# Attention over sorted edges: one group's work spread over three pipeline steps

## What was changed

Step i of the stage now scores group i, takes the maxima of group i-1 and sums group i-2; before, scores and maxima of group g and sums of group g-1 shared a step. Scores, turned records and node-change flags get three slots. GpSimd gathers two tiles as soon as the old sums of the same two tiles are done, and ScalarE builds one-hots in halves. The flags come from a matmul with a matrix that subtracts the neighbour's node number, scaled by ScalarE on its way out of PSUM, instead of two VectorE instructions. Adding the key term and multiplying by the query are now one function, called pair by pair. ScalarE's order in a step is: the second half of group i's one-hots, turned maxima, turned one-hots and records, six parts of group i+2, the first half for group i+1, the decay of old sums, flags, and the exponentials of group i-1. The stage's table of blocks shares memory with the third slot of the gathers. The diff is cut; ... stands for lines left out, removed lines of the steps among them.

```diff
-            nc.gpsimd.memset(blank[:, :, LOC:LOC + 1], -1.0).then_inc(padded, 1)
+            nc.gpsimd.memset(blank[:, :, LOC:LOC + 1], float(2 * P - 1)).then_inc(padded, 1)
...
-    recT = k.sb("recT", [K6, G, P], BF16)
+    recT = k.sb("recT", [K6, 3, G, P], BF16)
+    step_back = k.sb("step_back", [P, P])
...
-    locT = k.sb("locT", [P, 3, P])
-    fresh = k.sb("fresh", [P, P + 1])
-    drop = k.sb("drop", [P, P])
+    drop = k.sb("drop", [P, 3, P + 1])
...
-    compat = k.sb("compat", [P, G, H])
+    compat = k.sb("compat", [P, 3, G, H])
...
+    lent = kv[:, 2].rearrange("p t n -> p (t n)").bitcast(I32)
+    tile_block = lent[:, 0:TPP * P]
+    lifted = lent[0:1, TPP * P:TPP * P + ST // 4]
+    LENT = 3
...
-    gathered = [k.sem(f"gathered{s}") for s in range(3)]
+    gathered = [[k.sem(f"gathered{s}_{z}") for z in range(2)] for s in range(3)]
...
             def load_records(turn):
-                need(sp, compat_ready, turn.g - 2)
+                need(sp, pair_keyed, 4 * (turn.g - 2))
                 sp.dma_start(rec[:, turn.slot], rec_dram[bass.ds(turn.g * (G * P), G * P), :].rearrange("(p t) w -> p t w", t=G)).then_inc(rec_in[turn.slot], 16)
...
             def gather(turn, inside):
                 pool.wait_ge(rec_in[turn.slot], 16 * turn.used)
                 pool.sem_inc(pool_turn)
-                if not (isinstance(turn.g, int) and turn.g < 3):
-                    pool.wait_ge(tile_summed, G * (turn.g - 2))
+                if isinstance(turn.g, int) and turn.g == LENT - 1:
+                    pool.wait_ge(packing, 10)
                     pool.sem_inc(pool_turn)
-                for t in range(G):
-                    nc.gpsimd.indirect_dma_start(kv[:, turn.slot, t, 0:DH + DIM], None, kv_dram[:, :],
-                                                 bass.IndirectOffsetOnAxis(ap=rec[:, turn.slot, t, DST:DST + 1].bitcast(I32), axis=0)).then_inc(gathered[turn.slot], 16)
+                for u in range(G // 2):
+                    if not (isinstance(turn.g, int) and turn.g < 3):
+                        pool.wait_ge(tile_summed, G * (turn.g - 3) + 2 * u + 2)
+                        pool.sem_inc(pool_turn)
+                    for t in (2 * u, 2 * u + 1):
+                        nc.gpsimd.indirect_dma_start(kv[:, turn.slot, t, 0:DH + DIM], None, kv_dram[:, :],
+                                                     bass.IndirectOffsetOnAxis(ap=rec[:, turn.slot, t, DST:DST + 1].bitcast(I32), axis=0)).then_inc(gathered[turn.slot][u // 2], 16)
             walk(pool, 0, GROUPS - 1, GROUPS, gather)
...
+            def half_hot(turn, z):
+                need(act, tile_summed, G * (turn.g - 3) + 4 * z + 4)
+                for t in range(4 * z, 4 * z + 4):
                     nc.scalar.activation(hot[:, turn.slot, t], c["row"][:, :], ACT.Abs, bias=rec[:, turn.slot, t, LOC:LOC + 1], scale=-1.0).then_inc(distance, 1)
...
+                act.wait_ge(distance, 4 * (2 * turn.g + z + 1))
+                half = hot[:, turn.slot, 4 * z:4 * z + 4]
+                nc.scalar.activation(half, half, ACT.Relu, bias=1.0, scale=-1.0).then_inc(hot_built, 1)
+            def keep_turned_hot(turn, z):
...
+            nc.vector.memset(step_back[:, 0:1], 0.0).then_inc(cleared, 1)
+            nc.vector.tensor_tensor(step_back[:, 1:], c["ident"][:, 0:P - 1], c["ident"][:, 1:], ALU.subtract).then_inc(cleared, 1)
...
+            def score(turn, u):
                 keys = kv[:, turn.slot, 2 * u:2 * u + 2, 0:DH]
+                if u % 2 == 0:
+                    dve.wait_ge(gathered[turn.slot][u // 2], 64 * turn.used)
                 dve.wait_ge(pair_ready, 4 * turn.g + u + 1)
                 nc.vector.tensor_tensor(keys, keys, qk_ps[u % 2][:, :, DH:], ALU.add).then_inc(pair_keyed, 1)
...
                 dve.wait_ge(pair_keyed, 4 * turn.g + u + 1)
                 nc.vector.tensor_tensor(keys, keys, qk_ps[u % 2][:, :, 0:DH], ALU.mult).then_inc(pair_used, 1)
...
             def step(turn, inside):
...
+                i, m, s = turn, turn.after(-1), turn.after(-2)
+                if inside(-2):
+                    block_of = packed_blocks(dve, packed, s.g)
                     old = sums[:, bass.ds(block_of[0], 1), :]
                     values, weight = old[:, :, 0:DIM].rearrange("p a (h d) -> p (a h) d", h=H), old[:, :, DIM:].rearrange("p a h -> p (a h)")
...
+                    dve.wait_ge(keep_ready, s.g + 1)
+                    need(dve, tile_added, G * s.g)
                     nc.vector.tensor_tensor(values, values, spread(keep[:, :], DV), ALU.mult).then_inc(scaled, 1)
                     nc.vector.tensor_tensor(weight, weight, keep[:, :], ALU.mult).then_inc(scaled, 1)
...
+                    dve.wait_ge(exp_done, s.g + 1)
+                    weigh(s, 0)
+                if inside(-1):
+                    dve.wait_ge(compat_turned, m.g + 1)
+                    nc.vector.tensor_tensor_scan(run[:, :], drop[:, m.slot, 0:P], turn_ps[:, 1], -FAR, ALU.add, ALU.max).then_inc(run_ready, 1)
+                    need(dve, maximum_taken, m.g)
+                    nc.vector.tensor_scalar(drops[:, :, 1:G + 1], over(new_block[:, bass.ds(m.g * G, G)], H), 1.0, None, ALU.mult).then_inc(maximum_step, 1)
+                    nc.vector.tensor_scalar(found[:, :, 0:1], maxima[:, :, G:G + 1], 1.0, None, ALU.mult).then_inc(maximum_step, 1)
+                    dve.wait_ge(run_ready, m.g + 1)
+                    nc.vector.scalar_tensor_tensor(lasts[:, :], drop[:, m.slot, 1:P + 1], 0.0, run[:, :], ALU.is_lt, ALU.mult).then_inc(lasts_ready, 1)
+                if inside(-2):
+                    for u in range(1, 4):
+                        weigh(s, u)
+                    dve.wait_ge(scaled, 2 * s.g + 2)
+                    add(s, block_of, 0)
+                    add(s, block_of, 1)
                 if inside(0):
...
+                    score(i, 0)
+                if inside(-2):
+                    add(s, block_of, 2)
                 if inside(-1):
...
+                    dve.wait_ge(tops_ready, m.g + 1)
+                    nc.vector.tensor_scalar(absent[:, :], tops[:, :, H], 0.5, -FAR, ALU.is_lt, ALU.mult).then_inc(maximum_step, 1)
+                    dve.wait_ge(maximum_step, 5 * m.g + 3)
+                    nc.vector.tensor_tensor(found[:, :, 1:].rearrange("p h t -> p t h"), tops[:, :, 0:H], spread(absent[:, :], H), ALU.add).then_inc(maximum_step, 1)
+                if inside(-2):
+                    add(s, block_of, 3)
+                if inside(-1):
+                    dve.wait_ge(maximum_step, 5 * m.g + 4)
+                    nc.vector.tensor_tensor_scan(forward[:, :], drop_row[:, 0:ROWS], found_row[:, :], -FAR, ALU.add, ALU.max).then_inc(maximum_step, 1)
+                    dve.wait_ge(maximum_step, 5 * m.g + 5)
+                    nc.vector.tensor_tensor_scan(maxima_row[:, ::-1], drop_row[:, ROWS:0:-1], forward[:, ::-1], -FAR, ALU.add, ALU.max).then_inc(maximum_taken, 1)
+                    dve.wait_ge(maximum_taken, m.g + 1)
+                    nc.vector.tensor_tensor(fall[:, :], found[:, :, 0], maxima[:, :, 0], ALU.subtract).then_inc(fall_ready, 1)
                 if inside(0):
...
+                    score(i, 1)
+                if inside(-2):
+                    add(s, block_of, 4)
+                    add(s, block_of, 5)
+                if inside(0):
+                    score(i, 2)
+                    score(i, 3)
+                    dve.wait_ge(pair_used, 4 * i.g + 4)
+                    nc.vector.tensor_reduce(compat[:, i.slot], kv[:, i.slot, :, 0:DH].rearrange("p t (h d) -> p t h d", h=H), AX.X, ALU.add).then_inc(compat_ready, 1)
                 if inside(-1):
...
+                    dve.wait_ge(maxima_spread, m.g + 1)
+                    nc.vector.tensor_tensor(shifted[:, :, :], compat[:, m.slot], spread_ps, ALU.subtract).then_inc(shift_done, 1)
+                if inside(-2):
+                    add(s, block_of, 6)
+                    add(s, block_of, 7)
+            walk(dve, 0, GROUPS + 1, GROUPS, step)
...
             def step(turn, inside):
...
+                i, m, s, after = turn, turn.after(-1), turn.after(-2), turn.after(1)
+                if inside(-1):
+                    pe.wait_ge(compat_ready, m.g + 1)
+                    pe.wait_ge(drop_copied, m.g + 2 if inside(0) else m.g + 1)
+                    nc.tensor.transpose(turn_ps[:, 1], compat[:, m.slot].rearrange("p t h -> p (t h)"), c["ident"][:, :]).then_inc(compat_turned, 1)
+                if inside(0):
+                    pair(i, 0)
+                if inside(-2):
+                    sum_tile(s, 0)
+                if inside(-1):
+                    pe.wait_ge(lasts_ready, m.g + 1)
+                    need(pe, shift_done, m.g)
+                    nc.tensor.transpose(lastsT_ps, lasts[:, :], c["ident"][:, :]).then_inc(lasts_turned, 1)
+                if inside(0):
+                    turn_hot(i, 1)
+                if inside(-2):
+                    sum_tile(s, 1)
                 if inside(1):
...
```

(152 more changed lines are left out.)

85 lines of the change are left out of this document (15 added, 70 removed).

## The computation

```
qkv = x @ Wqkv + bqkv                       # q, k: 16 heads of 8; v: 16 heads of 16
qe = q[src] * SCALE + (edge_attr @ Wq_rpe + bq_rpe)
ke = k[dst] + (edge_attr @ Wk_rpe + bk_rpe)
compat = einsum('ehd,ehd->eh', qe, ke)
m = segment_max(compat, src)
ex = exp(compat - m[src])
attn = ex / (segment_sum(ex, src)[src] + 1e-16)
x = layernorm(x + segment_sum(v[dst] * attn, src))
...                                          # diffusion, GELU, a second layernorm
```

## Baseline

| what | value |
|---|---|
| profiled execution, span | 8792.4 us |
| measured time, median of 3 | 8795.56 us |
| PE busy | 6915.6 us (79%) |
| PEld busy | 4874.7 us (55%) |
| DVE busy | 6168.4 us (70%) |
| ACT busy | 4114.4 us (47%) |
| POOL busy | 4863.4 us (55%) |

### One profiled run, no edit

How to read it: one execution, slowest core, us unless ns; L and a number is a source line. 1 busy time by engine, 2 the same in 40 slices (tenths; PEclk the granted TensorE clock), 3 DMA queues, 4 the chain that set the end, 5 groups by cost and what they waited for, 6 DMA issues and landing times. The chain is left out here.

```text
span 8792.4 us, 190402 instructions
## 1 busy us (share of the span) xinstructions
PE 6915.6 (79%) x41774; PEld 4874.7 (55%) x41775; DVE 6168.4 (70%) x21936; ACT 4114.4 (47%) x11767; POOL 4863.4 (55%) x4940
## 2 busy tenths in 40 slices
PE   7767777777748888888888888888468888888885
PEld 3345555555536666666666666666444444444443
DVE  9867777777757777777777777777745555555557
ACT  2223333333324444444444444444157777777773
POOL 0057777777754444444444444444057777777772
PEclk9966565656559999999999999999578888888887
DMA  3420000000014444444444444446221111111112
GB/s 96 156 69 19 19 19 19 19 19 19 19 42 129 131 132 131 132 132 132 131 132 132 131 131 132 132 133 128 61 12 14 14 14 14 14 14 14 14 14 61
DMA packets 653061, 631.60 MB, mean 72 GB/s; under 512 B 186600, under 2 KB 568143, under 8 KB 653008
## 3 DMA queue, kind: packets, MB, share of 16 engines
q0 software_dynamic: 211328, 358.86, 16.7%
q1 hardware_dynamic: 413456, 246.43, 10.4%
q10 hardware_dynamic: 28224, 25.70, 0.8%
HBM read 540.28 MB, written 90.16 MB: 72 GB/s over the span
## 5 line engine op out<-in xcount | busy, mean ns | idle before, releaser
L798 POOL DMA_INDIRECT attend_kv<-kv_dram,attend_rec x1680 | 1619.0, 964 | 1974.6 <-PE attend_sum_ps L1026 1449.2
L1364 POOL DMA_INDIRECT diffuse_far<-stalks_dram,diffuse_rec x1680 | 1673.5, 996 | 803.8 <-issue 510.1
L591 POOL DMA_INDIRECT records_dram<-sort_rec,sort_row x1564 | 1567.4, 1002 | 523.6 <-issue 487.2
L1477 PE MATMUL diffuse_flow_ps<-diffuse_placed,diffuse_dst_hot 128*128 128x392 f32 x3360 | 1648.3, 607 | 220.9 <-DVE diffuse_placed L1440 218.7
L1026 PE MATMUL attend_sum_ps<-attend_kv,attend_hot 128*128 128x272 f32 x3360 | 1281.5, 500 | 288.4 <-DVE attend_kv L904 217.2
L547 PE MATMUL sort_other_ps<-all_ident,sort_src_f 128*128 128x128 f32 x1568 | 670.0, 427 | 585.0 <-DVE sort_junk_r L506 575.0
L577 ACT ACTIVATE sort_table<-sort_table_ps 128x98 f32<-128x98 f32 x1568 | 395.7, 252 | 1456.0 <-PE sort_table_ps L558 1396.5
L561 PE MATMUL sort_first_ps<-sort_table,sort_hot_pT 128*128 128x98 f32 x3136 | 1048.1, 434 | 0.0
L1026 PEld LDWEIGHTS attend_sum_ps<-attend_kv,attend_hot 128*128 128x128 f32 x3360 | 643.7, 225 | 729.2 <-DVE all_sums L911 413.0
L1440 DVE SCALAR_TENSOR_TENSOR diffuse_placed<-all_row,diffuse_of,diffuse_differs 128x392 f32<-128x392 f32 x1680 | 1007.8, 620 | 0.1
L911 DVE TENSOR_TENSOR all_sums<-all_sums,attend_sum_ps 128x272 f32 x1680 | 728.5, 434 | 345.4 <-PE attend_sum_ps L1026 206.5
(11 more groups left out here) (237 smaller groups left out, 14220.1 us busy)
## 6 DMA issues: line engine op xcount, KB each, us to landing
attend_q<-queries_dram SPq DMA_DIRECT2D x1680, 64.0 KB
attend_kv<-kv_dram,attend_rec POOLq DMA_INDIRECT x1680
diffuse_far<-stalks_dram,diffuse_rec POOLq DMA_INDIRECT x1680
records_dram<-project_blank SPq DMA_DIRECT2D x30, 868.0 KB, 22.0
attend_rec<-records_dram SPq DMA_DIRECT2D x210, 124.0 KB
diffuse_rec<-records_dram SPq DMA_DIRECT2D x210, 124.0 KB
records_dram<-sort_rec,sort_row POOLq DMA_INDIRECT x1564
kv_dram<-project_kv ACTq DMA_DIRECT2D x98, 192.0 KB, 2.2
```

What stands on the lines that cost most here:

```text
L591: nc.gpsimd.indirect_dma_start(rec_dram[:, :], bass.IndirectOffsetOnAxis(ap=row[0:parts, h, j:j + 1], axis=0), rec[0:parts, h, j], None).t ...
L798: nc.gpsimd.indirect_dma_start(kv[:, turn.slot, t, 0:DH + DIM], None, kv_dram[:, :], bass.IndirectOffsetOnAxis(ap=rec[:, turn.slot, t, DST ...
L1364: nc.gpsimd.indirect_dma_start(far[:, turn.slot, t], None, stalks_dram[:, :], bass.IndirectOffsetOnAxis(ap=rec[:, turn.slot, t, DST:DST + ...
L1477: nc.tensor.matmul(flow_ps[:, :, :], dst_hot[:, turn.slot, t], placed[:, t], start=False, stop=False).then_inc(tile_into, 1)
```

## Timing with the edit

Run time stayed within half a per cent, up by 0.33%.

The kernel after takes 8820.83 us, the median of six runs (8816.64 to 8823.24), against 8792.46 us for the kernel before beside it: a ratio of 1.0033, 95% interval [1.0022, 1.0045]. It is slightly slower; 8265 us had been predicted. The profiled execution spans 8814.9 us.

The account below looks back on a forecast made before the run. No engine fills the 16.9 us group; VectorE lacks 3.85 us. With 12.55 us of VectorE work plus 1.7 us of waits, period 14.3 us: 2.6 us x 210 = 546 us, less about 14 us fill, 530 us saved; 8265 us, range 8120 to 8520.

Parts of the forecast that it names:

- the 530 us that were expected: Whole attention stage: 2.6 us x 210 = 546 us saved, less one more fill step of about 14 us.
- the allowance for waits: VectorE's step in the attention stage: 1.7 us allowed for waits that stay after the change.
- 12.55 us of VectorE work: VectorE's work per group: 13.05 us before, less 0.51 us for two instructions taken off.
- steps of 14.3 us: Attention stage: predicted period per group, against 16.9 us before the change.
- The open fetch: Start of VectorE's step: block numbers fetched there, not under the long reduction; a remaining wait within the 1.7 us.
- the adds in pairs: VectorE's adds into the sums: still two at a time against two buffers; a remaining wait within the 1.7 us.
- TensorE's in-order queue: TensorE still has to hand the sums back in order; a remaining wait within the 1.7 us.
- The old waits ahead of the scores: VectorE waits (scores 118.3, absent flags 132.3 us in 1200 us), to be filled by other groups' work.
- the two flag instructions: Two instructions taken off VectorE: 40.2 + 32.1 us, 0.51 us a group.
- The feared way to slower: Last gathers and one-hots late every step, all slots in use: period 17.5 us, about 8,935 us; slower 0.07.

## Looking back

### Why the prediction was wrong

- **Main cause.** The change lost its gain neither in the gathers nor in extra work, but to the order at the head of VectorE's step. There the fetch of the block numbers, and behind it the decay of the old sums (their multiplication by a factor for the new maximum), stand ahead of the first weighting, and TensorE's sums begin with that weighting. The decay stood there before the change too, but the fetch ran under a long reduction, and TensorE waited 1.0 us a step for the weighting (146.6 us in 142 steps). Now it stands idle 2.3 us a step (327.4 us in 140), runs the start of every other step at half speed, and hands the third sum back late: VectorE waits 2.1 us a step for sums. With fetch and decay moved behind the weightings TensorE's wait is 0.6 us a step, and the kernel takes 8509.55 us instead of 8820.83. That order cost 311 us, over half of the 530 us that were expected. The gain is not one of the clock: steps with no part at half speed took 16.61 us in the kernel before, 16.44 in the changed one and 15.0 with the move.

- **The step that failed** is the allowance for waits. 12.55 us of VectorE work and 1.7 us of waits were to give steps of 14.3 us. The work measured 12.8 us, near enough. The waits measured 4.3 us: 2.1 for sums from TensorE, 0.95 before the decay, 0.96 where one add follows another (135.0 us in 140 steps), the rest in small gaps. The open fetch, the adds in pairs and TensorE's in-order queue had all been named; they were priced at less than half. Nor do such waits add up one by one: with the fetch hidden in two of three steps the idle time before the decay fell by 40 us in 2400, the waits for sums grew from 297.2 to 341.6 us, and the time stayed.

- **What went as forecast.** The old waits ahead of the scores (118.3 us in 2400) and of the flags of absent nodes (132.3) are gone, and so are the two flag instructions. The waits came back at other handovers: ahead of the adds 432.2 us instead of 230.1.

- **The clock, not thought of at all.** Filling VectorE's largest wait by moving a pair of scores ahead gave 8815.04 us, almost nothing, with TensorE's granted clock down from 0.95 to 0.83. With eight matmuls whose results nobody reads ahead of the first sum as well, the clock was 0.97 and the kernel took 8569.21 us. The added work does nothing for the result, and the clock is what the traces show to have risen with it; so the clock had very likely eaten the move's gain. The same matmuls alone took the changed kernel to 8733.65 us, 76 us less by the ratios to the kernel before. Its steps with a part at half speed take 17.69 us, the others 16.44, and every other step has one: 0.6 us a step, or about 130 us in 210 steps. But the kernel before lost 0.4 us a step in the same way (17.25 and 16.61 us, 19 of 30 steps), so the clock explains only a small part of the failure. The Trainium skill, "TensorE: Matmul & The Clock Gate", section "HAM oscillation — how this bites in real kernels", describes a loop that throttles TensorE anew in each turn by leaving it idle; this trace agrees in part, with 0.50 granted after 2.54 us of idle time, but in every other step and not in each.

- **The feared way to slower did not come.** Late gathers were named as the strongest way to a longer step, 17.5 us. Steps did take 17.1 us, but the first instruction on gathered rows waited 0.0 us. GpSimd waits more than before (1144.4 us against 988.5) without harm.

- **Fetch.** Before, the block numbers were fetched under the 1.22 us reduction, and the decay waited 2.0 us in all of 2400; now it waits 132.8. The fetch shows in the trace as two loads of 0.30 us each in both kernels; what changed is the work that it lies under. The Trainium skill, "Perfetto Trace Analysis", section "Sequencer Loop", says that the sequencer queues engine instructions and executes control instructions itself, which fits a fetch that hides behind a long instruction and shows behind short ones. But hiding it in two of three steps took only 0.28 us a step off that idle time, and the kernel still took 8835.30 us. Moving the decay alone behind the weightings gave 8728.67 us, a gain of 84. So neither alone is the cause; why the two together give 311 us, far more than the sum, is not shown.

- **What stays open.** With fetch and decay later, steps take 15.4 us, still 1.1 above the forecast. Those with no part at half speed take 15.0 us, which puts the clock's share near 0.4 us, an estimate from that trace; the clock was not held up in that version. Where the other 0.7 us go was not tried.

### What to carry to other kernels

In a pipeline over several groups, look for the instruction on one engine that starts the other's chain, and issue it before anything that only the first engine needs. Price a step by walking both in-order programs from handover to handover, not by one engine's work plus an allowance. When a wait has been filled and the time stays, look at TensorE's granted clock before concluding that the wait was off the path.

### What the runs showed of the hardware

- Less waiting can cost clock. Moving a pair of scores ahead on VectorE took away TensorE's second wait in a step (162.5 us in 2400) and shortened the one before its first sum from 2.3 to 1.9 us a step, but put a wait of 0.75 us shortly ahead of it. Half speed went from 1.7 to 4.9 us in the first 16 us of a step, from every other step to every one. Eight matmuls nobody reads, ahead of the first sum, then took the time from 1.0017 of the kernel before to 0.9753.
- Where the half speed lies counts, not only how long it is. Under the first sums it made a step 1.25 us longer (17.69 against 16.44 us); with the same added matmuls alone it lay at the end of the step and made it 0.5 us longer (17.0 against 16.5), and the kernel was 76 us faster with a mean clock of 0.95 in both.
- Two adds to sums at computed addresses, one waiting for the other, stand 0.39 us apart, while two steps on scores that depend on each other in the same way, at fixed addresses, stand 0.04 us apart (from 4225.27 + 0.41 to 4225.72 us). That the address is the reason was not tried.
